# The node update of a graph layer moved into the steps of its edge stage

## What was changed

The second stage is gone as a stage. A chunk of nodes now has a front (loading, transposes, centring) in step `fronts[c]` of the edge pipeline, a back (variance, root product) one step later, a sum of bias, `x` and root product three steps after the front, and a close (degree, mean of the messages, their addition, store) in step `closes[c]`, once the groups added so far are past the chunk's nodes. All additions of nodes are on VectorE, in place in a ring of 10 chunks; the broadcast bias, the reciprocal of the degree and the mean of 14 of 16 blocks lie in PSUM. Steps go up to 102. Windows are counted in single blocks of 128 nodes (2 to 6 of them) and share PSUM banks in pairs; the centred rows have one PSUM buffer where they had two, gathered rows 6 buffers where they had 8, maps 3 where they had 4. Part of `agg` is cleared by a DMA, and 6 groups where it were 7 are gathered in the setup. A further sweep is made if the destinations do not keep to the assumed bound.

```diff
-EARLY = 7
-SLOTS = 8
-MAP_SLOTS = 4
+EARLY = 6
+SLOTS = 6
+MAP_SLOTS = 3
...
-SECTIONS = ((0, 45, 2), (45, 85, 3), (85, 98, 4))
+SECTIONS = ((0, 18, 2), (18, 40, 3), (40, 59, 4), (59, 76, 5), (76, 98, 6))
 PAD_NODE = 1 << 20
 EPS = 1e-5
-RECIP_SHIFT = 9
+RECIP_SHIFT = 14
...
+CB = 16
+RING = 10
+DIRECT = 14
+FRONT_PACE = 2
+def chunk_steps(groups, chunks, blocks, edges, edges_in_group):
+    fronts, closes = [], []
+    for c in range(chunks):
+        front = FRONT_PACE * c
+        if c >= RING:
+            front = max(front, closes[c - RING] + 4)
+        if c:
+            front = max(front, fronts[-1] + 1)
+        fronts.append(front)
+        past = [s for s in range(4, groups + 3) if low_bound(s - 3, blocks, edges, edges_in_group) >= CB * (c + 1) + 0.01]
+        close = past[0] if past else groups + 3
+        closes.append(max([close, front + 3] + [n + 1 for n in closes[-1:]]))
+    return fronts, closes
+def low_bound(g, blocks, edges, edges_in_group):
+    return blocks * (max(g - 1, 0) * edges_in_group / edges) ** 2
...
+                sp.wait_ge(zeros_made, 1)
+                sp.dma_start(agg[:, 0:DMA_END].rearrange("p (n z) -> p n z", n=ZERO_ROWS),
+                             zeros[:].unsqueeze(1).broadcast_to([P, ZERO_ROWS, ZERO_ROW])).then_inc(agg_zero_in, 16)
...
+            ps_xc, ps_n, ps_msg, ps_root = bank[0][:, 0:P], bank[1], bank[3], bank[6]
+            ps_var, ps_nvar = bank[2][:, 0:GT], bank[2][:, 16:16 + CB]
+            ps_win = [bank[4 + t // 2][:, t % 2 * 256:t % 2 * 256 + MAX_WIN * CW] for t in range(GT)]
+            pv_bias, pv_rdeg = bank[7][:, 0:C], bank[7][:, C:C + CB]
+            pv_mean = bank[7][:, C + CB:C + CB + DIRECT * C]
...
+                        load_maps(0)
+                        for s in range(-2, STEPS + 1):
+                            if 0 <= s + 1 < GRP and s >= 0:
+                                load_maps(s + 1)
+                            if s - 1 in close:
+                                store_nodes(close[s - 1])
+                            if s + 2 in front:
+                                load_nodes(front[s + 2])
...
                         def add_window(g, t, start):
                             win = win_of(g)
-                            dve.wait_ge(S["win_made"], g * GT + t + 1)
+                            if g == 0 and t == 0:
+                                dve.wait_ge(agg_zero_in, 16)
+                            dve.wait_ge(S["win_made"], g * GT + t // 2 * 2 + 2)
                             if g * GT + t:
                                 dve.wait_ge(S["win_added"], g * GT + t)
-                            a = agg[:, ds(start * BW, win * BW)]
-                            nc.vector.tensor_tensor(a, a, ps_win[t][:, 0:win * BW], ALU.add
+                            a = agg[:, ds(start * CW, win * CW)]
+                            nc.vector.tensor_tensor(a, a, ps_win[t][:, 0:win * CW], ALU.add
                                                     ).then_inc(S["win_added"], 1)
-                        for s in range(GRP + 3):
-                            new, mid, near, old = s < GRP, 0 <= s - 1 < GRP, 0 <= s - 2 < GRP, s >= 3
+                        blocks = lambda a, n: a.rearrange("p (b c) -> p b c", b=n)
+                        def add_bias(c):
+                            dve.wait_ge(T["bias_up"], 1)
+                            dve.wait_ge(T["xt"], c + 1)
+                            nodes = blocks(node[c % RING][:], CB)
+                            nc.vector.tensor_tensor(nodes, nodes, pv_bias.unsqueeze(1).broadcast_to([P, CB, C]), ALU.add
+                                                    ).then_inc(T["biased"], 1)
...
+                        def scale_root(c):
+                            dve.wait_ge(T["root"], c + 1)
+                            dve.wait_ge(T["rstd"], c + 1)
+                            product = blocks(ps_root[:], CB)
+                            nc.vector.tensor_tensor(product, product, nrstd[c % 2][:].unsqueeze(2).broadcast_to([P, CB, C]),
+                                                    ALU.mult).then_inc(T["part"], 1)
+                        def add_root(c):
+                            dve.wait_ge(T["part"], c + 1)
+                            dve.wait_ge(T["biased"], c + 1)
+                            nc.vector.tensor_tensor(node[c % RING][:], node[c % RING][:], ps_root[:], ALU.add
+                                                    ).then_inc(T["summed"], 1)
...
+                        def degree(c, s):
+                            dve.wait_ge(S["win_added"], min(s - 3, GRP) * GT)
+                            if c:
+                                dve.wait_ge(T["rdeg"], c)
+                            nc.vector.tensor_scalar(deg[:], sums_of(c)[:, :, C], 1.0, None, ALU.max).then_inc(T["deg"], 1)
...
+                        def mean_message(c):
+                            dve.wait_ge(T["rdeg"], c + 1)
+                            if c:
+                                dve.wait_ge(T["closed"], c)
+                            nc.vector.tensor_tensor(
+                                blocks(pv_mean, DIRECT), sums_of(c)[:, 0:DIRECT, 0:C],
+                                pv_rdeg[:, 0:DIRECT].unsqueeze(2).broadcast_to([P, DIRECT, C]), ALU.mult
+                            ).then_inc(T["mean"], 1)
+                            nc.vector.tensor_tensor(
+                                blocks(last_mean[:], CB - DIRECT), sums_of(c)[:, DIRECT:CB, 0:C],
+                                pv_rdeg[:, DIRECT:CB].unsqueeze(2).broadcast_to([P, CB - DIRECT, C]), ALU.mult
+                            ).then_inc(T["last_mean"], 1)
+                        def add_mean(c):
+                            nodes = node[c % RING]
+                            dve.wait_ge(T["summed"], c + 1)
+                            dve.wait_ge(T["mean"], c + 1)
+                            nc.vector.tensor_tensor(nodes[:, 0:DIRECT * C], nodes[:, 0:DIRECT * C], pv_mean, ALU.add
+                                                    ).then_inc(T["closed"], 1)
+                            dve.wait_ge(T["last_mean"], 2 * c + 1)
+                            nc.vector.tensor_tensor(nodes[:, DIRECT * C:CC], nodes[:, DIRECT * C:CC], last_mean[:], ALU.add
+                                                    ).then_inc(T["last_mean"], 1)
+                        for s in range(STEPS):
+                            new, mid, near, old = s < GRP, 0 <= s - 1 < GRP, 0 <= s - 2 < GRP, 0 <= s - 3 < GRP
                             starts = window_starts(s - 3) if old else None
+                            for n, (g0, g1, win) in enumerate(SECTIONS):
+                                if s == max(g0 - 1, 0):
+                                    make_masks(n)
                             if mid:
                                 spread_rows(s - 1)
+                            if s in close:
+                                degree(close[s], s)
                             if new:
                                 turn(s)
+                            if s in close:
+                                invert_degree(close[s])
                             if near:
                                 place(s - 2)
+                            if s in close:
+                                mean_message(close[s])
+                            if mid:
+                                invert(s - 1)
+                            if s in close:
+                                dve.wait_ge(T["mean"], close[s] + 1)
+                                dve.wait_ge(T["last_mean"], 2 * close[s] + 1)
                             if old:
                                 add_window(s - 3, 0, starts[0])
                             if mid:
-                                invert(s - 1)
+                                scale_mask(s - 1)
                             if old:
                                 add_window(s - 3, 1, starts[1])
-                            if mid:
-                                scale_mask(s - 1)
                             if old:
                                 add_window(s - 3, 2, starts[2])
+                            if s in summing:
+                                invert_nodes(summing[s])
+                            if old:
                                 add_window(s - 3, 3, starts[3])
+                            if s in summing:
+                                add_bias(summing[s])
+                                scale_root(summing[s])
+                            if s in close and summing.get(s) != close[s]:
+                                add_mean(close[s])
+                            if s in summing:
+                                add_root(summing[s])
+                            if s in close and summing.get(s) == close[s]:
+                                add_mean(close[s])
                         dve.wait_ge(S["win_added"], TILES)
...
                         def center_rows(g):
-                            if g >= 2:
```

(136 more changed lines are left out.)

432 lines of the change are left out of this document (146 added, 286 removed).

## The program it belongs to

```python
h = relu(layernorm(x))                                   # [100000, 32], no affine part
basis = 9 products of two hat functions of edge_attr     # [50000, 9]
messages = einsum('ek,ei,kio->eo', basis, h[src], weight)
out = zeros.at[dst].add(messages)
degree = zeros.at[dst].add(1)
out = out / maximum(degree, 1)[:, None] + h @ root_w.T + root_b
return x + out
```

## Baseline

| before | |
|---|---|
| median of 3 runs | 699.58 us |
| profiled execution, its own time | 698.17 us |
| span in the profile | 696.4 us |
| mean granted TensorE clock | 0.986 |
| TensorE busy | 567.8 us (82%) |
| VectorE busy | 563.5 us (81%) |
| ScalarE busy | 363.4 us (52%) |
| GpSimd busy | 531.1 us (76%) |
| first gather of the edge stage, start | 43.2 us |
| last window added to `agg`, end | 514.4 us |

### Its profile

One profiled execution on the slowest core, in us unless ns is written; L12 is line 12 of the kernel. 1 busy time (PEld: TensorE's weight loads), 2 busy tenths in 40 slices (PEclk: granted clock), 3 DMA queues, 4 the chain that ended last, 5 costly groups with the idle time before them and its releaser, 6 DMA issues. The chain is left out here.

```text
span 696.4 us, 14685 instructions
## 1 busy us (share of the span) xinstructions
PE 567.8 (82%) x4039; PEld 504.1 (72%) x4039; DVE 563.5 (81%) x1264; ACT 363.4 (52%) x1103; POOL 531.1 (76%) x496
## 2 busy tenths in 40 slices
PE   1019888888887778888888888898869999999994
PEld 0008888888886777777888777788748887777773
DVE  8935888888876677777877777788866999999997
ACT  5625566656655445454545454545425655555552
POOL 6757777777777777777777777777425999999997
PEclk9999999999999999999999999999988999999998
DMA  3656556555545444444444444535004666666664
GB/s 67 166 116 150 136 143 151 142 141 154 141 136 134 107 120 120 117 122 118 122 115 126 117 123 106 134 106 132 11 17 90 152 151 151 151 151 151 151 151 101
DMA packets 135967, 86.80 MB, mean 125 GB/s; under 512 B 116696, under 2 KB 122970, under 8 KB 135806
## 3 DMA queue, kind: packets, MB, share of 16 engines
q1 hardware_dynamic: 122332, 79.20, 43.9%
q0 software_dynamic: 12544, 6.45, 7.0%
q10 hardware_dynamic: 1028, 0.41, 0.3%
HBM read 71.60 MB, written 14.41 MB: 123 GB/s over the span
## 5 line engine op out<-in xcount | busy, mean ns | idle before, releaser
L127 POOL DMA_INDIRECT xg<-in_x_dram,src_idx x364 | 343.5, 944 | 114.8 <-issue 113.9
L615 PE MATMUL bank<-w_bd,spread 128*128 128x128 f32 x1764 | 225.8, 283 | 0.5 <-DVE placed L488 0.5
L615 PEld LDWEIGHTS bank<-w_bd,spread 128*128 128x128 f32 x1764 | 209.6, 196 | 0.9 <-DVE placed L488 0.9
L506 DVE TENSOR_TENSOR agg<-agg,bank 128x132 f32 (+2 forms) x392 | 131.5, 336 | 46.8 <-DVE agg L506 21.0
L476 DVE SCALAR_TENSOR_TENSOR spread<-bank,maps 128x1024 f32<-128x1024 f32 x98 | 120.0, 1224 | 22.0 <-issue 14.5
L547 ACT ACTIVATE sq<-bank 128x128 f32<-128x128 f32 x98 | 27.1, 277 | 207.9 <-PE bank L599 207.9
L627 PE MATMUL bank<-placed,onehot 128*128 128x132 f32 (+2 forms) x784 | 134.7, 315 | 0.0
L574 ACT ACTIVATE away<-iota_row,minus_plane 128x128 f32<-128x128 f32 x392 | 125.5, 399 | 0.0
L627 PEld LDWEIGHTS bank<-placed,onehot 128*128 128x128 f32 x784 | 115.7, 192 | 3.7 <-DVE agg L506 1.0
L749 POOL TENSOR_TENSOR xb<-xin,bias 128x512 f32<-128x512 f32 x49 | 82.0, 1673 | 19.4 <-POOLq L645 19.4
L756 POOL TENSOR_TENSOR part<-mean_msg,xb 128x512 f32<-128x512 f32 x49 | 79.3, 1619 | 16.4 <-DVE mean_msg L858 10.5
(11 more groups left out here) (95 smaller groups left out, 601.2 us busy)
## 6 DMA issues: line engine op xcount, KB each, us to landing
maps<-basis_maps SPq DMA_DIRECT2D x392, 128.0 KB
xin<-in_x_dram SPq DMA_DIRECT2D x48, 256.0 KB, 3.1
out_dram<-res SPq DMA_DIRECT2D x48, 256.0 KB, 2.8
xg<-in_x_dram,src_idx POOLq DMA_INDIRECT x364
basis_maps<-maps_r SPq DMA_DIRECT2D x1, 1024.0 KB
basis_maps<-maps_r SPq DMA_DIRECT2D x1, 512.0 KB
xg_early<-in_x_dram,src_idx POOLq DMA_INDIRECT x28, 2.5
attr_r<-in_edge_attr_dram ACTq DMA_DIRECT2D x1, 384.0 KB
```

The source lines that it names most:

```text
L127: return nc.gpsimd.indirect_dma_start(out=rows, out_offset=None, in_=x, in_offset=bass.IndirectOffsetOnAxis(idx, 0)).then_inc(landed, 16)
L506: nc.vector.tensor_tensor(a, a, ps_win[t][:, 0:win * BW], ALU.add).then_inc(S["win_added"], 1)
L615: last = nc.tensor.matmul(ps_msg[:, 0:GT * C], spread[g % 2][:, n, :], w_bd[:, k, :], start=(n == 0), stop=(n == K - 1))
```

## Measured

The kernel now needs 4.4% more time.

The kernel takes 730.15 us (median of 4 runs, 728.11 to 732.0) where the kernel before takes 699.54 us: a ratio of 1.044, 95% interval 1.0411 to 1.0469. It is slower by 4.4%, and the forecast was faster by 8%.

The account below looks back on a forecast made before the run. GpSimd's gathers were to set the pace up to step 55, then VectorE's work, with TensorE as full in the last 15 steps: 293, 112, 98 and 129 us make 632, plus 12 gives 644 us, range 622 to 678.

Parts of the forecast that it names:

- Removing the node stage: After the edge stage: the node stage's 192 us alone goes; 12 us remain for masks, last store and end of sweep.
- The price of the work on VectorE: A chunk on VectorE: five passes at 0.68 us, two split, 0.6 small; 4.3 us, 4.0 with overlap; degree 0.2.
- The gathers as the pace up to step 55 (293 us): Start at 43 us, then 50 steps at the gathers' 5.0 us; VectorE needs 4.3 to 5.0; reaches 293 us.
- Steps 55 to 73 at 6.2 us, 73 to 86 at 7.5, and the last 15 at 8.6: Later steps with 0.56, 0.77, then nearly one chunk each: 112, 98 and 129 us.
- The named way to the other side (718 us): TensorE's centring waits for spreading, degree for GpSimd: 1.5 us more in each of last 46 steps; 718 us, slower 0.09.

## Review

### Why the prediction was wrong

**Main cause.** The kernel after is slower because the node work of two successive chunks makes TensorE and VectorE wait for each other, in a ring. There is one buffer for the root product. The sum of a chunk (bias, `x` and scaled root product), which frees it, stands last in VectorE's step, and TensorE's root product of the next chunk stands before the centring that VectorE's next step starts from. So late steps took 13.0 us, with TensorE idle for 4.3 of them and then VectorE for 4.3. With the sum moved one step earlier, one number changed and no work taken out, the kernel took 644.17 us instead of 730.15; TensorE's 64.5 us of waiting for that sum were gone, and steps of 13.0 us became 7.8. With the sum left in its step but moved ahead of the window additions, that wait fell to 19.8 us and the kernel took 672.11 us. With the ring open the change is a gain of 8%, with most of its wait gone one of 4%. How the 28 us between those two divide between the rest of that wait and the different order of the work is open.

**Removing the node stage.** The prediction took out the 192 us in which the node stage ran alone, and put 12 at the end for masks, the last store and the end of the sweep, behind three more steps of 8.6 us after the last spreading: 38 us. Measured were 34.5 instead of 192.7. That was right in kind and size, though the size owes something to luck: five chunks are closed there, and a wait of the ring is still among them. With the sum a step earlier it was 26.0.

**The price of the work on VectorE.** The prediction had passes over 512 columns at 0.68 us and a degree of 0.2, with small work 4.3 us a chunk (its terms, as given, add up to 4.4). Measured were 0.68 to 0.69 and 0.16 us, and the node instructions of VectorE in the late step add up to 4.35 us: right.

**The gathers as the pace up to step 55 (293 us).** Wrong, by 42 us: the spreading of step 55 started at 334.9 us. With no node work at all it started at 289.5, so the gathers' pace itself was right. The prediction compared the gathers' 5.0 us a step with VectorE's work only and left TensorE out, and it spread the chunks evenly, one in 3 steps, where the schedule opens one in 2 in the first 20. Nearly all of the miss is there: these 20 steps took 113.6 us, against 75.3 without node work; from there to step 55 it was 177.7 against 170.1. From 45 to 135 us TensorE was busy 83 of 90 us, VectorE 58. With three quarters of TensorE's node work left out, the first 20 steps took 90.7 us instead of 113.6; with VectorE's sums cut short they took 113.2. In the 50 steps after them no engine sets the pace alone: without node work they take 250.4 us, with all of it 277.5, and cutting VectorE's sums gives back 20 of the 27, cutting TensorE's work 8, the earlier sum 10. How the remaining waits of that part hang together is open.

**Steps 55 to 73 at 6.2 us, 73 to 86 at 7.5, and the last 15 at 8.6 "with TensorE as full as VectorE".** This is the step that failed for the outcome. It priced a step at the larger of two engines' work and took for granted that they overlap. The times between the starts of the spreadings, the last row to the end of the span:

| | predicted | after | sum a step earlier |
|---|---|---|---|
| to step 55 | 293 | 334.9 | 327.9 |
| 55 to 73 | 112 | 118.2 | 109.5 |
| 73 to 86 | 98 | 114.1 | 89.2 |
| 86 to the end | 141 | 159.3 | 115.1 |

From step 55 on the misses grow, 6, 16 and 18 us, as more steps have the front of a chunk (its transposes and centring) right after a front. One such step was 13.0 us: 8.7 of VectorE, then 4.3 in which TensorE did the root product, the centring and the next group's centring. The last column also shows that 8.6 us was too high for a step that does overlap: with a sum and a close in it, it took 7.8 us, and with only one of them 5.8 to 6.4. So the 644 us of the prediction and the 644 us of the kernel with the earlier sum agree by luck, by two errors that cancel: 35 us too little early and 37 too much late.

**The named way to the other side (718 us).** It had the right kind, engines waiting for each other in the heavy steps, and nearly the right time, but the wrong waits. The degree took 0.16 us and waited for nobody. The centring of an edge group did wait for the spreading of the group before, 21.0 us in all, but 19.8 of them in the 50 middle steps and next to nothing in the heavy ones. The wait that counted was the root product's for the sum, 64.5 us, and nobody had looked at its buffer, which went from two to one. A chance of 0.09 for slower was too low for a plan in which every engine's order is fixed and several buffers are single.

### What to carry to other kernels

Where stages are merged into the steps of one pipeline, price a step not only by each engine's work but by its rings: for each single buffer, find where its reader stands in one engine's order and its next writer in the other's, and what stands behind that writer. If the reader is last in its step and the writer comes before what the next step starts from, the step costs the sum of both parts (here 8.7 + 4.3 us) and not the larger. Here the ring showed in the profile as TensorE at 75% and VectorE at 69% in the late stretch, with one wait that always had the same releaser. Moving the reader a step earlier is a change of one number and was worth more than taking work away: it gave 86 us, where leaving out 14 of 16 blocks of VectorE's sums gave 53 and three quarters of TensorE's node work 55. Also look at where in a schedule the work falls before averaging it: one chunk in 3 steps up to step 55 was one in 2 in the first 20, and there TensorE was full.

### What the runs showed of the hardware

TensorE slowed down after such waits. The eight matmuls of a root product took 1.05 us in the kernel with the earlier sum and 2.04 us right behind a wait of 4.33 us, near a factor of two, as from 2.4 to 1.2 GHz. The granted clock shows it in that step of the kernel after: 1.00 from 612.6 to 617.1 us ahead of the wait, 0.50 from 621.4 to 623.5 us behind it, and 1.00 again from 624.8 to 627.0 us. From 434 to 692 us it was 0.88, against 1.00 from 434 to 615 us in the kernel with the earlier sum. So the ring cost twice, once for the wait and about 1.5 us for slow matmuls behind it (2.04 + 1.52 against 1.05 + 1.02). The Trainium skill, page "TensorE: Matmul & The Clock Gate", section "HAM oscillation — how this bites in real kernels", tells that waits between bursts of matmuls put the engine back on half its clock; the trace agrees.

Reading 16 strided numbers for the degree took VectorE 1.18 us on average while GpSimd did additions in the node stage before, and 0.16 us after, where GpSimd only starts gathers. The Trainium skill, page "SBUF — State Buffer", section "Who interferes with whom", has VectorE and GpSimd share a pair of ports that one of them holds for a whole instruction, and counts `tensor_scalar`, the operation of the degree, among those that can need it. The trace of the kernel before agrees. At 518.54 and 531.57 us, with no addition of GpSimd running, the degree took 0.16 us. At 679.46 us it fell into an addition that ran from 678.95 to 680.67, took 1.24 us and ended at 680.70, just behind it. No run changed this by itself.
